# A routed expert layer: choices in quarters, lanes made one choice at a time, block facts shared with GpSimd, up products by halves of the slots

## The chip, the cores and the metric

The kernel runs on one core of a Trainium2 chip. The metric is device time in microseconds (us), the median over several executions. One execution was also profiled; the trace counts its times from the start of the profiled span.

## What is computed

A layer on 2 x 1024 tokens of width 256, in fp32: an expert layer with half weight, an attention layer, and the same expert layer again, each on normalised input and added to its input.

```python
x = x + 0.5 * _L0_ffn_ref(_layernorm(x, axis=-1), L0_ffn_Wg, L0_ffn_w1, L0_ffn_w2)
x = x + _L0_attn_ref(_layernorm(x, axis=-1), L0_attn_Wq, L0_attn_Wk, L0_attn_Wv, L0_attn_Wo)
x = x + 0.5 * _L0_ffn_ref(_layernorm(x, axis=-1), L0_ffn_Wg, L0_ffn_w1, L0_ffn_w2)
```

The change lies in the expert layer. Each of 2048 tokens chooses 2 of 8 experts; an expert takes its first 640 choices (C) in order of tokens:

```python
probs = jax.nn.softmax(xr @ Wg, axis=-1)
gate_vals, expert_idx = jax.lax.top_k(probs, K)
...
pos = jnp.sum((jnp.cumsum(oh, axis=0) - 1) * oh, axis=1)
kept = pos < C
...
dispatched = xr[dispatch_mask.reshape(-1) % S].reshape(E, C, d)
h = jax.nn.relu(jnp.einsum('ecd,edf->ecf', dispatched, w1))
expert_out = jnp.einsum('ecf,efd->ecd', h, w2)
```

## The kernel before

The function `ffn` is built twice, for the first and the third line above; its names end in `_a` and `_b`. It writes one instruction list for each engine by hand, and semaphores order them. Tokens lie in 16 row tiles of 128. Matrix products of fp32 are made of three: each factor is split into a rounded part (`hi`, made by ScalarE) and the rest (`lo`, made by VectorE), and TensorE adds hi*hi, hi*lo and lo*hi.

**Routing.** ScalarE scales the rows, TensorE turns each tile and multiplies it by the gate's weights, four tiles to a PSUM bank (`lbank`). VectorE copies the logits, takes the maxima (`top`) and their indices (`topi`), makes one-hots and counts, in two halves of eight tiles. A prefix sum on VectorE and two matmuls give each of the 4096 choices its position. The choices lie as 32 columns (`CHOICES`) on 128 partitions. A position is divided into a block of 128 slots (40 blocks, `BLOCKS`: five to an expert) and a lane in it.

**Learning the rows.** For each column a matmul with the lane one-hots (`lanes`, 128 x 128, bf16) and the facts (`facts`, 40 blocks times a number) adds up, in the bank `learn`, which token stands in each slot. Fact 0 is the block's indicator, fact 1 the indicator times the lane (ScalarE), fact 2 times the tile's base (VectorE), facts 3 to 5 are three bf16 parts of the gate weight. The first three (`ROWFACTS`) are learnt ahead of the experts (line 377), the weights inside the first expert's up product. ScalarE copies the sums, VectorE makes `row_in` and `row_out` of them (lines 626 to 632), then the gate weights (635 to 644) and facts 3 to 5 (646). GpSimd then gathers the rows of an expert from DRAM by indirect DMA, five tiles of 128 rows (`ROWTILES`, line 312), and later adds results to the output in the same way (320).

**Experts.** TensorE turns the gathered rows in three groups (tiles 0 and 1, 2 and 3, 4; `TURNS`, line 396). ScalarE and VectorE split them into `xthi` and `xtlo`. `up_product` (412) makes 16 tiles of 128 hidden units by 320 slots in four banks; for each of eight groups of hidden units (f) it goes through both halves of the slots (c):

```python
pe.wait_ge(xtlo_ok, NT * (e + 1))
pe.wait_ge(w1lo_ok, KD * (e + 1))
for f in range(KF):
    for c in range(2):
        i = 2 * f + c
```

ScalarE applies relu (`hhi`, 508), VectorE takes the rest (`hlo`, 664), and `down_tile` (431) makes five tiles of results. The first expert stands ahead of a loop over the other seven; in the loop the turns of an expert lie between the down tiles of the one before.

Of the kernel before, what the change touches and what calls it, by code (L numbers as in the profile page):

```python
# [82 lines left out]
def ffn(nc, X, x_dram, Wg, w1, w2, xn_dram, acc, consts, out_dram, norm, tag):  # L83
# [11 lines left out]
    with ExitStack() as ctx:  # L95
# [10 lines left out]
        HT = TILES // 2  # L106
# [50 lines left out]
        learnt = sb("learnt", [P, FACTS, BLOCKS], F32)  # L157
# [45 lines left out]
        learnt_ok = sem("learnt_ok")  # L203
        s_idx = sem("s_idx")
# [27 lines left out]
        FIRST_BANKS = [up[3], turn, up[2]]  # L232
# [16 lines left out]
        WEIGHTS_AFTER = 2  # L249
# [54 lines left out]
        def _(pool):  # L304
# [32 lines left out]
        def _(pe):  # L337
# [43 lines left out]
            def learn_weights():  # L381
                pe.wait_ge(facts_ok, 5)
                pe.wait_ge(learnt_ok, 1)
# [53 lines left out]
            for i in range(NT):  # L437
                turn_rows(0, i, FIRST_BANKS[i])
# [12 lines left out]
        def _(act):  # L451
# [44 lines left out]
            def copy_learnt(i, first, n):  # L496
                act.wait_ge(learn_ok, i + 1)
                act.copy(learnt[:, first:first + n, :], learn[:, first * BLOCKS:(first + n) * BLOCKS].rearrange(
                    "p (f b) -> p f b", f=n)).then_inc(learnt_ok, 1)

            def relu(e, f):
                for c in range(2):
                    i = 2 * f + c
# [14 lines left out]
            def up_part(e):  # L518
                for f in range(KF):
                    relu(e, f)  # L520
                    split_w2(e, f)
                    if isinstance(e, int) and e == 0 and f == WEIGHTS_AFTER + 1:
                        copy_learnt(1, ROWFACTS, FACTS - ROWFACTS)
# [4 lines left out]
            for i in range(NT):  # L528
# [18 lines left out]
        def _(dve):  # L547
# [18 lines left out]
            for half in range(2):  # L566
                a, b = half * HT, (half + 1) * HT
# [10 lines left out]
                for k in range(TOPK):  # L578
                    step(dve.tensor_tensor(onehot[:, k, a:b, :], iota[:, a:b, :],
                                           expert[:, k, a:b].rearrange("p (t o) -> p t o", o=1).to_broadcast(  # L580
                                               [P, HT, EXPERTS]), ALU.is_equal), k == TOPK - 1)
# [38 lines left out]
            dve.tensor_tensor(fact(2), fact(0), spread(tile_base[:, :], BLOCKS), ALU.mult).then_inc(facts_ok, 1)  # L620
            for c in range(1, LP):
                make_lanes(c)


            dve.wait_ge(learnt_ok, 1)
            dve.tensor_tensor(nidx[:, 0, :], learnt[:, 1, :], learnt[:, 2, :], ALU.add).then_inc(s_idx, 1)
            dve.tensor_scalar(nidx[:, 2, :], learnt[:, 0, :], -1.0, 1.0, ALU.mult, ALU.add).then_inc(s_idx, 1)
            dve.wait_ge(s_idx, 2)
            dve.tensor_copy(row_in[:, :], nidx[:, 0, :]).then_inc(rows_ok, 1)
            dve.tensor_tensor(nidx[:, 2, :], nidx[:, 2, :], spare[:, :], ALU.mult).then_inc(s_idx, 1)  # L630
# [28 lines left out]
            def rest_relu(e, f):  # L659
                for c in range(2):  # L660
                    i = 2 * f + c
# [6 lines left out]
            def add_weights():  # L668
                dve.wait_ge(learnt_ok, 2)
                dve.tensor_tensor(nidx[:, 1, :], learnt[:, 3, :], learnt[:, 4, :], ALU.add).then_inc(s_idx, 1)  # L670
                dve.wait_ge(s_idx, 4)
                dve.tensor_tensor(rscale[:, :], nidx[:, 1, :], learnt[:, 5, :], ALU.add).then_inc(rows_ok, 1)

            def up_part(e):
                for f in range(KF):
                    rest_relu(e, f)
                    rest_w2(e, f)
                    if isinstance(e, int) and e == 0 and f == WEIGHTS_AFTER + 1:
                        add_weights()

            for i in range(NT):
# [1004 lines left out]
```

## Time and profile before

| | |
|---|---|
| median of 3 executions | 957.82 us (957.67 to 958.02) |
| profiled execution: its time, its span | 955.32 us, 953.1 us |
| TensorE busy (matmuls) | 842.5 us, 88% of the span |
| VectorE busy | 545.0 us, 57% |
| ScalarE busy | 476.4 us, 50% |
| GpSimd busy | 248.0 us, 26% |
| mean granted clock of TensorE | 0.923 of full speed |

The busy share of an engine is over the whole span and hides that stages differ. PE is TensorE (PEld its weight loads), DVE VectorE, ACT ScalarE, POOL GpSimd. A number such as L412 is a line of the kernel before.

### The profile page before, as it was taken

Reading aid. Unit: us, or ns where it says so; the run is one execution under the profiler, and the core shown is the slowest. Engines: PE = TensorE matmul, PEld = TensorE weight load, DVE = VectorE, ACT = ScalarE, POOL = GpSimd, SP = SyncE. Lnnn points to the kernel's source line nnn. Section 1 sums busy time; section 2 is a strip of 40 time slices with the busy share of each in tenths; the row PEclk is TensorE's granted clock in tenths of the full one; section 3 lists DMA queues with packets and bytes.
Section 4 is the critical chain, followed back from the end, with each engine's and each line's share of the span. In section 5 each row is a group of like instructions: output and inputs, shape, how many; then the busy total and the mean of one; then the engine's idle time right before and its main releaser. Section 6 shows DMA issues by size and latency. Waiting matters only on the chain. (4 is left out here: it accounts for less than half of the span.)

```text
span 953.1 us, 18103 instructions
## 1 busy us (share of the span) xinstructions
PE 842.5 (88%) x6604; PEld 707.7 (74%) x6604; DVE 545.0 (57%) x1281; ACT 476.4 (50%) x1057; POOL 248.0 (26%) x210
## 2 busy tenths in 40 slices
PE   6379999999994698899999999887379999999993
PEld 6369999999994576545555554367279999999993
DVE  6754565444640667878888885047754465444640
ACT  6134455444541341167777777836134455444540
POOL 0034334543313164000000000000135334553322
PEclk9999999999998686599999999986579999999997
DMA  9315544554413649412223000006415543554414
GB/s 321 125 51 133 122 93 90 137 134 125 78 21 66 190 121 241 100 31 43 52 53 102 3 3 2 1 0 210 148 51 134 126 101 88 124 138 127 77 17 116
DMA packets 61178, 92.76 MB, mean 97 GB/s; under 512 B 8376, under 2 KB 49976, under 8 KB 60152
## 3 DMA queue, kind: packets, MB, share of 16 engines
q1 hardware_dynamic: 45768, 71.12, 24.9%
q0 software_dynamic: 15360, 20.98, 13.6%
q8 instruction: 31, 0.51, 0.2%
q14 instruction: 19, 0.16, 0.1%
HBM read 68.62 MB, written 27.53 MB: 101 GB/s over the span
## 5 line engine op out<-in xcount | busy, mean ns | idle before, releaser
L1226 DVE TENSOR_REDUCE a_piecemax<-a_ring 128x1 f32<-128x512 f32 (+1 forms) x256 | 149.2, 647 | 11.8 <-PE a_ring L1197 5.5
L1443 ACT ACTIVATE a_probs<-bank 128x512 f32<-128x512 f32 (+1 forms) x256 | 126.0, 579 | 24.7 <-PE bank L1185 13.6
L1197 PE MATMUL a_ring<-kt,qt 50*128 50x512 f32 (+3 forms) x384 | 126.8, 449 | 3.4 <-DMA qt<-q_parts 2.7
L1360 PE MATMUL bank<-qt,kt 52*128 52x512 f32 (+1 forms) x256 | 101.1, 467 | 5.7 <-ACT a_probs L1443 3.7
L664 DVE SCALAR_TENSOR_TENSOR hlo_a<-up_a,hhi_a 128x320 fp32r<-128x320 f32 x128 | 62.9, 491 | 75.6 <-ACT hhi_a L508 72.6
L664 DVE SCALAR_TENSOR_TENSOR hlo_b<-up_b,hhi_b 128x320 fp32r<-128x320 f32 x128 | 62.9, 491 | 75.1 <-ACT hhi_b L508 72.0
L320 POOL DMA_INDIRECT accumulated<-ysb_a,row_out_a x40 | 62.9, 1572 | 129.5 <-ACT ysb_a L516 105.2
L320 POOL DMA_INDIRECT accumulated<-ysb_b,row_out_b x40 | 62.8, 1571 | 129.0 <-ACT ysb_b L516 105.3
L431 PE MATMUL down_a<-w2hi_a,hhi_a 128*128 128x256 f32 x320 | 92.3, 288 | 0.0
L431 PE MATMUL down_b<-w2hi_b,hhi_b 128*128 128x256 f32 x320 | 92.3, 288 | 0.0
L431 PE MATMUL down_a<-w2lo_a,hhi_a 128*128 128x256 f32 x320 | 90.6, 283 | 0.0
L431 PE MATMUL down_a<-w2hi_a,hlo_a 128*128 128x256 f32 x320 | 90.6, 283 | 0.0
L431 PE MATMUL down_b<-w2hi_b,hlo_b 128*128 128x256 f32 x320 | 90.5, 283 | 0.0
L431 PE MATMUL down_b<-w2lo_b,hhi_b 128*128 128x256 f32 x320 | 90.5, 283 | 0.0
L1360 PEld LDWEIGHTS bank<-qt,kt 52*128 52x128 f32 x256 | 45.1, 189 | 50.9 <-ACT a_probs L1443 36.2
L412 PE MATMUL up_a<-xthi_a,w1hi_a 128*128 128x320 f32 x256 | 80.4, 314 | 0.9 <-DVE xtlo_a L656 0.9
L412 PE MATMUL up_b<-xthi_b,w1hi_b 128*128 128x320 f32 x256 | 80.1, 313 | 0.9 <-DVE xtlo_b L656 0.9
L412 PE MATMUL up_a<-xtlo_a,w1hi_a 128*128 128x320 f32 x256 | 80.1, 313 | 0.0
L412 PE MATMUL up_a<-xthi_a,w1lo_a 128*128 128x320 f32 x256 | 80.0, 312 | 0.0
L412 PE MATMUL up_b<-xthi_b,w1lo_b 128*128 128x320 f32 x256 | 79.8, 312 | 0.0
L412 PE MATMUL up_b<-xtlo_b,w1hi_b 128*128 128x320 f32 x256 | 79.8, 312 | 0.0
L1376 PE MATMUL bank<-a_probs,a_vg 128*32 128x512 f32 (+3 forms) x768 | 79.6, 501 | 0.2 <-ACT a_probs L1440 0.2
(274 smaller groups left out, 2088.6 us busy)
## 6 DMA issues: line engine op xcount, KB each, us to landing
w1raw_a<-in_L_ffn_w SPq DMA_DIRECT2D x8, 1024.0 KB, 6.2
w2raw_a<-in_L_ffn_w SPq DMA_DIRECT2D x8, 1024.0 KB, 5.5
w1raw_b<-in_L_ffn_w SPq DMA_DIRECT2D x8, 1024.0 KB, 6.2
w2raw_b<-in_L_ffn_w SPq DMA_DIRECT2D x8, 1024.0 KB, 5.5
qt<-q_parts SPq DMA_DIRECT2D x16, 256.0 KB, 5.3
X<-in_L_attn_x SPq DMA_DIRECT2D x4, 512.0 KB, 5.7
normalised<-xn_a SPq DMA_DIRECT2D x4, 512.0 KB, 12.1
X<-accumulated SPq DMA_DIRECT2D x4, 512.0 KB, 5.8
```

What stands on the lines that cost most here:

```text
L320: pool.indirect_dma_start(out=acc[:, :], out_offset=bass.IndirectOffsetOnAxis(ap=row_out[:, e * ROWTILES + r:e * ROWTILES + r + 1], axis=0 ...
L412: mm = pe.matmul(o, w[:, k, f * P:(f + 1) * P], x[:, a:a + HALFCAP], start=(n == 0), stop=(n == 3 * KD - 1))
L431: mm = pe.matmul(o, h[:, f, r * P:(r + 1) * P], w[:, f, :], start=(n == 0), stop=(n == 3 * KF - 1))
L664: dve.scalar_tensor_tensor(hlo[:, f, a:a + HALFCAP], up[i % 4][:, 0:HALFCAP], 0.0, hhi[:, f, a:a + HALFCAP].bitcast(F32), ALU.max, ALU.sub ...
L1197: mm = pe.matmul(bank[:, at * w:(at + 1) * w], self.qt[lane:lane + MROWS, 2 * m + q, i * P:(i + 1) * P], self.kt[lane:lane + MROWS, m, k0: ...
L1226: dve.tensor_reduce(self.piecemax[:, par, p, i:i + 1, k0 // BANK], self.ring[use % len(self.ring)][:, 0:w], AX.X, ALU.max, negate=True).th ...
L1360: mm = pe.matmul(bank[:, 0:w], keys, qt[lane:lane + KROWS, 2 * n + p, q0:q0 + w], start=True, stop=True, skip_group_check=True)
L1376: mm = pe.matmul(oT[2 * HD * hh:2 * HD * (hh + 1), q0 - c * BANK:q0 - c * BANK + w], vg[:, n % 2, j, :], probs[r % NPROBS][:, hh, 0:w], st ...
L1443: act.activation(to[:, p, par, :], score[k % SCORES][:, 0:w], ACT.Exp).then_inc(expd, 1)
```

## The change

- The choices (maxima, indices, one-hots, counts) are taken in four quarters of four tiles, not in two halves. The rest of the first expert's w1 is made after the second quarter, as it was after the first half.
- `lanes` are made one choice at a time, by a scalar comparison with a per-partition scalar on a 128 x 128 tile, 32 in all, in place of four operations that compare two tensors for eight choices each.
- Fact 2 (times the tile's base) is divided by quarters of the choices: GpSimd makes three, VectorE the last. ScalarE's fact 1 is made in four quarters. TensorE waits for each quarter apart (`bases_ok`, `facts_ok`).
- The sums of the row facts are read from the bank by VectorE, without ScalarE's copy, with `row_in` first. GpSimd's first gathers wait for `row_in` alone (`rows_ok` 1).
- An up product goes through all hidden units for the first half of the slots, then for the second (in every expert). The first half waits for two of the three turns. In the first expert the third turn stands behind the fourth up tile, in the bank `down1`, and the weights are learnt behind the sixth tile as before. The waits of the down product for `hlo` go by halves.

```diff
@@ GpSimd
+            pool.wait_ge(s_block, 1)
+            for c in range(LP - 1):
+                a, b = c * LC, (c + 1) * LC
+                pool.tensor_tensor(facts[:, a:b, 2, :], facts[:, a:b, 0, :], tile_base[:, a:b].rearrange(
+                    "p (c o) -> p c o", o=1).to_broadcast([P, LC, BLOCKS]), ALU.mult).then_inc(bases_ok, 1)
             pool.wait_ge(s_xnout, 16 * LNG)
-            pool.wait_ge(rows_ok, 2)
+            pool.wait_ge(rows_ok, 1)
             gather(0)
             gather(1)
+            pool.wait_ge(rows_ok, 2)
@@ TensorE
                     if first == 0:
                         pe.wait_ge(lanes_ok, c + 1)
-                        if c == 0:
-                            pe.wait_ge(facts_ok, 2)
+                        if c == LP - 1:
+                            pe.wait_ge(lanes_ok, LP + 1)
+                        else:
+                            pe.wait_ge(bases_ok, c + 1)
+                        pe.wait_ge(facts_ok, c + 1)
...
             def up_product(e):
-                pe.wait_ge(xtlo_ok, NT * (e + 1))
+
                 pe.wait_ge(w1lo_ok, KD * (e + 1))
-                for f in range(KF):
-                    for c in range(2):
-                        i = 2 * f + c
+                for c in range(2):
+                    pe.wait_ge(xtlo_ok, NT * e + (2, NT)[c])
+                    for f in range(KF):
+                        i = KF * c + f
...
-                    if isinstance(e, int) and e == 0 and f == WEIGHTS_AFTER:
-                        learn_weights()
+                        if isinstance(e, int) and e == 0 and i == LAST_TURN_AFTER:
+                            turn_rows(0, NT - 1, FIRST_BANKS[NT - 1])
+                        if isinstance(e, int) and e == 0 and i == WEIGHTS_AFTER:
+                            learn_weights()
...
+                if r in (0, 2):
+
+                    pe.wait_ge(hlo_ok, NH * e + (KF if r == 0 else NH))
                 for f in range(KF):
                     if r == 0:
-                        pe.wait_ge(hlo_ok, NH * e + 2 * (f + 1))
                         pe.wait_ge(w2lo_ok, KF * e + f + 1)
...
@@ ScalarE
-            act.activation(facts[:, :, 1, :], facts[:, :, 0, :], ACT.Copy, scale=lane[:, :]).then_inc(facts_ok, 1)
-            copy_learnt(0, 0, ROWFACTS)
-            for i in range(NT):
+            for c in range(LP):
+                a, b = c * LC, (c + 1) * LC
+                act.activation(facts[:, a:b, 1, :], facts[:, a:b, 0, :], ACT.Copy, scale=lane[:, :]).then_inc(facts_ok, 1)
+            for i in range(2):
                 split_rows(0, i, FIRST_BANKS[i])
@@ VectorE
-            for half in range(2):
-                a, b = half * HT, (half + 1) * HT
+            for quarter in range(LNG):
+                a, b = quarter * LNT, (quarter + 1) * LNT
...
-                if half == 0:
+                if quarter == LNG // 2 - 1:
                     for k in range(KD):
                         rest_w1(0, k)
...
             def make_lanes(c):
-                dve.tensor_tensor(lanes[:, c * LC:(c + 1) * LC, :], lane_iota[:, :].rearrange(
-                    "p (o s) -> p o s", o=1).to_broadcast([P, LC, P]), at_lane[:, c * LC:(c + 1) * LC].rearrange(
-                    "p (c o) -> p c o", o=1).to_broadcast([P, LC, P]), ALU.is_equal).then_inc(lanes_ok, 1)
-
-            make_lanes(0)
+                for j in range(c * LC, (c + 1) * LC):
+                    made = dve.tensor_scalar(lanes[:, j, :], lane_iota[:, :], at_lane[:, j:j + 1], None, ALU.is_equal)
+                made.then_inc(lanes_ok, 1)
...
+            sums = lambda f: learn[:, f * BLOCKS:(f + 1) * BLOCKS]
+            dve.wait_ge(learn_ok, 1)
+            dve.tensor_copy(nidx[:, 1, :], sums(2)).then_inc(s_idx, 1)
+            dve.wait_ge(s_idx, 1)
+            dve.tensor_tensor(row_in[:, :], nidx[:, 1, :], sums(1), ALU.add).then_inc(rows_ok, 1)
+            dve.tensor_tensor(nidx[:, 0, :], nidx[:, 1, :], sums(1), ALU.add).then_inc(s_idx, 1)
+            dve.scalar_tensor_tensor(nidx[:, 2, :], sums(0), 0.0, spare[:, :], ALU.is_equal, ALU.mult).then_inc(s_idx, 1)
             dve.wait_ge(s_idx, 3)
             dve.tensor_tensor(row_out[:, :], nidx[:, 0, :], nidx[:, 2, :], ALU.add).then_inc(rows_ok, 1)
```

VectorE's list from the block's indicator to the row numbers was, in the first block:

```order
L610 TENSOR_TENSOR facts_a<-block_iota_a,at_block_a 128x32x40 [waits s_vec]
L614 TENSOR_TENSOR lanes_a<-lane_iota_a,at_lane_a 128x1024
L620 TENSOR_TENSOR facts_a<-facts_a,tile_base_a 128x32x40 [waits s_block_a]
L614 TENSOR_TENSOR lanes_a<-lane_iota_a,at_lane_a 128x1024 x3
L626 TENSOR_TENSOR nidx_a<-learnt_a 128x40 [waits learnt_ok_a]
L627 TENSOR_SCALAR nidx_a<-learnt_a 128x40
L629 CAST row_in_a<-nidx_a 128x40 [waits s_idx_a]
L630 TENSOR_TENSOR nidx_a<-nidx_a,spare_a 128x40
L632 TENSOR_TENSOR row_out_a<-nidx_a 128x40 [waits s_idx_a]
```

The same stretch of VectorE's list is now (line numbers are the changed kernel's):

```order
L631 TENSOR_TENSOR facts_a<-block_iota_a,at_block_a 128x32x40 [waits s_vec]
L636 TENSOR_SCALAR lanes_a<-lane_iota_a,at_lane_a 128x128 x24
L642 TENSOR_TENSOR facts_a<-facts_a,tile_base_a 128x8x40 [waits s_block_a]
L636 TENSOR_SCALAR lanes_a<-lane_iota_a,at_lane_a 128x128 x8
L650 COPY nidx_a<-learn_a 128x40 [waits learn_ok_a]
L652 TENSOR_TENSOR row_in_a<-nidx_a,learn_a 128x40 [waits s_idx_a]
L653 TENSOR_TENSOR nidx_a<-nidx_a,learn_a 128x40
L654 SCALAR_TENSOR_TENSOR nidx_a<-learn_a,spare_a 128x40
L656 TENSOR_TENSOR row_out_a<-nidx_a 128x40 [waits s_idx_a]
```

Four large comparisons have become 32 small ones, three quarters of the tile-base product have left VectorE, and `row_in` stands two instructions behind the wait for the sums. GpSimd's list has three instructions ahead of its gathers that weren't there:

```order
L332 TENSOR_TENSOR facts_a<-facts_a,tile_base_a 128x8x40 [waits s_block_a]
L332 TENSOR_TENSOR facts_a<-facts_a,tile_base_a 128x8x40 x2
L314 DMA xe_a<-normalised,row_in_a 128x256 [waits s_xnout_a,rows_ok_a]
L314 DMA xe_a<-normalised,row_in_a 128x256 x4
L314 DMA xe_a<-normalised,row_in_a 128x256 [waits turned_a]
```

They wait for the block's indicator; the gathers behind them wait, as before, for the row numbers and the written rows. TensorE's list ahead of the first up product was:

```order
L396 MATMUL up_a<-identf_a,xe_a 128x128 [waits xe_in1_a,xe_in0_a]
L396 MATMUL up_a<-identf_a,xe_a 128x128 x3
L396 MATMUL turn_a<-identf_a,xe_a 128x128 [waits xtlo_ok_a,xe_in3_a,xe_in2_a]
L396 MATMUL turn_a<-identf_a,xe_a 128x128 x3
L396 MATMUL up_a<-identf_a,xe_a 128x128 [waits xe_in4_a]
L396 MATMUL up_a<-identf_a,xe_a 128x128
L412 MATMUL up_a<-xthi_a,w1hi_a 128x320 [waits w1lo_ok_a,xtlo_ok_a]
```

In the changed kernel the third turn (its wait for `xe_in4`) stands behind the fourth up tile; 24 matmuls lie between its place before and its place now, of which the first and the last three rows are shown:

```order
L409 MATMUL turn_a<-identf_a,xe_a 128x128 x3
L426 MATMUL up_a<-xthi_a,w1hi_a 128x320 [waits xtlo_ok_a,w1lo_ok_a]
...
L426 MATMUL up_a<-xthi_a,w1hi_a 128x320
L426 MATMUL up_a<-xtlo_a,w1hi_a 128x320
L426 MATMUL up_a<-xthi_a,w1lo_a 128x320
L409 MATMUL down_a<-identf_a,xe_a 128x128 [waits xe_in4_a]
L409 MATMUL down_a<-identf_a,xe_a 128x128
L426 MATMUL up_a<-xthi_a,w1hi_a 128x320 [waits hlo_ok_a]
```

The up product thus no longer has the fifth gather in front of it.

## Rows read from the trace of the kernel before

**Rows 1.** The page: engines, busy us, share of the span, instructions.

```profile
PE 842.5 (88%) x6604; PEld 707.7 (74%) x6604; DVE 545.0 (57%) x1281; ACT 476.4 (50%) x1057; POOL 248.0 (26%) x210
```

**Rows 2.** Chain that ended last, second block: start us, us, engine, tile, line, count.

```profile
677.26 1.49 DVE facts_b L610
...
684.75 0.99 PE learn_b L377 x8
...
694.37 3.57 DMA xe_b<-normalised,row_in_b
...
699.60 7.08 PE up_b L412 x36
...
720.10 0.44 PE turn_b L396 x4
...
726.72 0.22 PE turn_b L396 x2
...
732.69 14.08 PE up_b L412 x96
```

**Rows 3.** Timeline of VectorE, 670 to 678 us: start, us, instruction, count, idle before.

```profile
670.88 0.19 DVE L571 COPY logits_b<-down_b 128x32 f32<-128x32 f32 x1 [3.25 <-PE down_b L350]
671.10 0.64 DVE L574 MAX8 top_b<-logits_b 128x8 f32<-128x8 f32 x8
671.78 0.09 DVE L576 MATCH_VALUE_LOAD topi_b<-top_b,logits_b 128x8 f32 x1
...
672.80 0.16 DVE L576 FIND_INDEX8 topi_b<-top_b,logits_b 128x8 uint32<-128x8 f32 x1
...
673.90 0.23 DVE L588 CAST countb_b<-count_b 128x128 bf16<-128x128 f32 x1
674.05 0.42 DVE L589 TENSOR_TENSOR_SCAN upto_b<-restart_b,count_b 128x128 f32<-128x128 f32 x1
...
674.71 0.28 DVE L591 TENSOR_TENSOR shifted_b<-logits_b,top_b 128x128 f32<-128x128 f32 x1
...
676.32 0.18 DVE L600 TENSOR_SCALAR rounded_b<-pos_b 128x32 f32<-128x32 f32 x1
676.41 0.17 DVE L601 TENSOR_SCALAR outside_b<-pos_b 128x32 f32<-128x32 f32 x1
```

**Rows 4.** Timeline of the projection stage: VectorE and GpSimd, two stretches.

```profile
334.07 0.17 DVE L53 TENSOR_SCALAR p_nwt<-p_veps 128x4 f32<-128x4 f32 x1
...
342.42 3.79 POOL L872 TENSOR_TENSOR p_rot<-p_terms 128x512 f32<-128x512 f32 x3
...
343.81 1.17 DVE L53 TENSOR_SCALAR p_nwt<-p_veps 128x4 f32<-128x4 f32 x1
```

**Rows 5.** GpSimd's groups by shape: count, busy us, mean ns, idle before.

```profile
L1329 POOL TENSOR_TENSOR attended<-a_orow,a_rsum 128x256 f32<-128x256 f32 x16 | 9.9, 620 | 212.6 <-DVE a_rsum L1467 212.6
```

**Rows 6.** Timelines of VectorE and GpSimd in the second block, 686 to 694 us.

```profile
686.72 0.20 DVE L632 TENSOR_TENSOR row_out_b<-nidx_b 128x40 uint32<-128x40 f32 x1
...
687.75 1.05 POOL L312 DMA_INDIRECT xe_b<-normalised,row_in_b  x1 [62.13 <-DVE row_out_b L632]
...
688.95 4.29 DVE L646 TENSOR_TENSOR facts_b<-facts_b,wpart_b 128x1280 bf16<-128x1280 bf16 x3
689.11 2.18 POOL L312 DMA_INDIRECT xe_b<-normalised,row_in_b  x1 [0.30 <-issue]
691.59 1.08 POOL L312 DMA_INDIRECT xe_b<-normalised,row_in_b  x1 [0.30 <-issue]
692.97 1.10 POOL L312 DMA_INDIRECT xe_b<-normalised,row_in_b  x1 [0.30 <-issue]
```

**Rows 7.** Timeline of the second turn of the first expert, second block.

```profile
696.03 1.09 PE L396 MATMUL turn_b<-identf_b,xe_b 128*128 128x128 f32 x4 [1.69 <-DMA xe_b<-normalised,row_in_b]
...
697.77 0.69 DVE L656 TENSOR_TENSOR xtlo_b<-turn_b,xthi_b 128x512 fp32r<-128x512 f32 x1 [2.08 <-ACT xthi_b L494]
```

**Rows 8.** Windows: busy us of each engine, granted clock, DMA share, GB/s.

```profile
699.60:702.90 3.30, 3.30 (x12) 3.30 (x13) 0.49 (x1) 0.44 (x1) 2.69 (x3) 0.50 0.26 77
```

More of the change, by code:

```diff
@@ L230, in ffn @@
         NT = len(TURNS)
-        FIRST_BANKS = [up[3], turn, up[2]]
+        FIRST_BANKS = [up[3], turn, down[1]]
         def turned_view(bank, i):
@@ L494, in split_rows, with copy_weights, relu @@
                 act.copy(part(xthi[:, :], i), turned_view(bank, i)).then_inc(xthi_ok, 1)
[L496 to L503, printed above, removed]
+            def copy_weights():
+                act.wait_ge(learn_ok, 2)
+                act.copy(learnt[:, :, :], learn[:, ROWFACTS * BLOCKS:FACTS * BLOCKS].rearrange(
+                    "p (f b) -> p f b", b=BLOCKS)).then_inc(learnt_ok, 1)
+            def relu(e, n):
+                for i in (2 * n, 2 * n + 1):
+                    c, f = divmod(i, KF)
                     act.wait_ge(up_ok, NH * e + i + 1)
@@ L518, in up_part @@
             def up_part(e):
[L519 to L523, printed above, removed]
+                for n in range(KF):
+                    relu(e, n)
+                    if isinstance(e, int) and e == 0 and n == LAST_TURN_AFTER // 2:
+                        split_rows(0, NT - 1, FIRST_BANKS[NT - 1])
+                    split_w2(e, n)
+                    if isinstance(e, int) and e == 0 and n == WEIGHTS_AFTER // 2 + 1:
+                        copy_weights()
             act.wait_ge(s_block, 1)
[L526 to L528 removed]
+            for c in range(LP):
+                a, b = c * LC, (c + 1) * LC
+                act.activation(facts[:, a:b, 1, :], facts[:, a:b, 0, :], ACT.Copy, scale=lane[:, :]).then_inc(facts_ok, 1)
+            for i in range(2):
                 split_rows(0, i, FIRST_BANKS[i])
@@ L613, in make_lanes @@
             def make_lanes(c):
-                dve.tensor_tensor(lanes[:, c * LC:(c + 1) * LC, :], lane_iota[:, :].rearrange(
-                    "p (o s) -> p o s", o=1).to_broadcast([P, LC, P]), at_lane[:, c * LC:(c + 1) * LC].rearrange(
-                    "p (c o) -> p c o", o=1).to_broadcast([P, LC, P]), ALU.is_equal).then_inc(lanes_ok, 1)
-            make_lanes(0)
-            dve.wait_ge(s_block, 1)
[L620 to L630, printed above, removed]
+                for j in range(c * LC, (c + 1) * LC):
+                    made = dve.tensor_scalar(lanes[:, j, :], lane_iota[:, :], at_lane[:, j:j + 1], None, ALU.is_equal)
+                made.then_inc(lanes_ok, 1)
+            for c in range(LP - 1):
+                make_lanes(c)
+            dve.wait_ge(s_block, 1)
+            dve.tensor_tensor(facts[:, CHOICES - LC:CHOICES, 2, :], facts[:, CHOICES - LC:CHOICES, 0, :],
+                              tile_base[:, CHOICES - LC:CHOICES].rearrange("p (c o) -> p c o", o=1).to_broadcast(
+                                  [P, LC, BLOCKS]), ALU.mult).then_inc(lanes_ok, 1)
+            make_lanes(LP - 1)
+            sums = lambda f: learn[:, f * BLOCKS:(f + 1) * BLOCKS]
[5 more added lines that the diff above has]
+            dve.scalar_tensor_tensor(nidx[:, 2, :], sums(0), 0.0, spare[:, :], ALU.is_equal, ALU.mult).then_inc(s_idx, 1)
             dve.wait_ge(s_idx, 3)
@@ L657, in rest_rows, with rest_relu @@
                                   ALU.subtract).then_inc(xtlo_ok, 1)
-            def rest_relu(e, f):
-                for c in range(2):
-                    i = 2 * f + c
+            def rest_relu(e, n):
+                for i in (2 * n, 2 * n + 1):
+                    c, f = divmod(i, KF)
                     dve.wait_ge(hhi_ok, NH * e + i + 1)
@@ L668, in add_weights @@
             def add_weights():
-                dve.wait_ge(learnt_ok, 2)
-                dve.tensor_tensor(nidx[:, 1, :], learnt[:, 3, :], learnt[:, 4, :], ALU.add).then_inc(s_idx, 1)
+                dve.wait_ge(learnt_ok, 1)
+                dve.tensor_tensor(nidx[:, 1, :], learnt[:, 0, :], learnt[:, 1, :], ALU.add).then_inc(s_idx, 1)
                 dve.wait_ge(s_idx, 4)
-                dve.tensor_tensor(rscale[:, :], nidx[:, 1, :], learnt[:, 5, :], ALU.add).then_inc(rows_ok, 1)
+                dve.tensor_tensor(rscale[:, :], nidx[:, 1, :], learnt[:, 2, :], ALU.add).then_inc(rows_ok, 1)
             def up_part(e):
[L675 to L678, printed above, removed]
+                for n in range(KF):
+                    rest_relu(e, n)
+                    if isinstance(e, int) and e == 0 and n == LAST_TURN_AFTER // 2:
+                        rest_rows(0, NT - 1, FIRST_BANKS[NT - 1])
+                    rest_w2(e, n)
+                    if isinstance(e, int) and e == 0 and n == WEIGHTS_AFTER // 2 + 1:
                         add_weights()
-            for i in range(NT):
+            for i in range(2):
                 rest_rows(0, i, FIRST_BANKS[i])
```

13 lines of the change are left out of this document (7 added, 6 removed).

## Prediction

> **What bounds the kernel now.** I read the page first, then the chain that ended last, then the timelines of the stretches in which TensorE stands in that chain and is not busy. The page says that TensorE is busy for 88% of the span [rows 1]. The chain then says where the other part is. Inside the loop over experts it is TensorE from end to end: an up product of 96 matmuls takes 14.08 us and the next step starts at once [rows 2], so whatever the change does to the order of those tiles can only cost there. But ahead of the first expert, between the gate's last logits at 670.88 [rows 3] and the first up product at 699.60 [rows 2], TensorE does almost nothing for 28.7 us, and the chain runs through VectorE, a short run of matmuls, GpSimd's gathers and their DMAs. The kernel has two such blocks (the names end in _a and _b); I work on the second, whose rows stand above; the first repeats them closely, so each gain counts twice.
>
> **The change, part by part**, in one block.
>
> *Quarters.* After the last logits VectorE used to take eight maxima and eight index searches, and now takes four of each. Eight maxima take 0.64, so each after the first adds about 0.07; eight pairs of value load and search start from 671.78 to 672.80 for seven steps, so 0.146 each [rows 3]. Four fewer of each: 0.28 + 0.58 = **0.86 us gained**, on the path. What the shorter one-hots save I leave out. The third quarter must then be done in VectorE's idle time ahead of 670.88, which is 3.25 us [rows 3]. A quarter costs about 2.05 by the same rows (copy, four maxima, four searches, four small operations), and dividing the first half in two delays what follows by some 0.6; that leaves 0.8 us of cover. Gone, it would eat the gain first.
>
> *Lanes and block facts.* The stage runs from the end of the block indicator, 677.26 + 1.49 = 678.75, to the start of the last eight learning matmuls at 684.75 [rows 2]: 6.0 us, all VectorE. Now VectorE makes 32 lane tiles of 128 one by one, with a per-lane scalar, 16-bit in and out, and one quarter (320 elements) of the tile-base product. No such scalar operation stands in the trace. Its nearest rows: a 32-element scalar operation leads to the next in 0.09 (676.32 to 676.41), a 128-element cast of fp32 in 0.15 (673.90 to 674.05) [rows 3]. These are the bounds, 2.9 and 4.8 us for 32. In bytes read the new one (256) lies between 128 and 512, so I take 0.11: 3.5 us. The quarter product is a quarter of 1.49 plus a little: 0.41. VectorE alone: 3.9 us.
>
> But three quarters of that product go to GpSimd, at the same time. A GpSimd product of 256 elements takes 620 ns [rows 5], so 320 take 0.775. The rows show what happens to VectorE meanwhile: in the projection, while three GpSimd products ran from 342.42 for 3.79 us, a four-element scalar operation that otherwise takes 0.17 took 1.17, until the second of them had ended [rows 4]. So VectorE's SBUF-only operation waits for the whole GpSimd instruction, and gets in between two of them. I therefore add GpSimd's three, less the 0.1 or so that each waiting operation has already spent: 3 x 0.67 = 2.0. Stage: 3.9 + 2.0 + 0.05 for the handover = 6.0 us, **gain 0.0** (0.6 gained to 1.3 lost over the bounds of the lane operation). ScalarE's quarters of the lane fact run beside it. TensorE's added waits have only the learning matmuls behind them, and the first three groups' inputs are there well before the last lane.
>
> *Row numbers.* ScalarE's copy goes, VectorE reads the sums from the bank, and GpSimd waits for row_in alone. From the last learning matmul at 684.75 + 0.99 = 685.74, row_out ended at 686.92 and the first gather started at 687.75, 0.83 later [rows 2, 6]. After: one copy and one sum, about 0.45, then 0.83: the first gather starts 1.28 after the matmuls instead of 2.01. That is not what the path gains, though, because of the next term.
>
> *The gathers.* The three weight products of line 646, started at 688.95, take 4.29 in all, 1.43 each. The second gather starts 0.16 after the first of them and takes 2.18, ending 691.29; the third ends 692.67 and the fourth 694.07 [rows 6]. Those ends lie 0.83 to 0.91 after the ends of the three products (690.38, 691.81, 693.24): a gather that starts during such a product waits for its end. The products move up only a little: row_in at 0.45, row_out starting at 0.67, then 2.23 from row_out's start to the first product as before [rows 6]: 2.90 after the matmuls. Now the second gather starts at 1.28 + 1.05 + 0.31 = 2.64, ahead of it by 0.26, and goes free; the third meets the first product and the fourth the second, so that the fourth ends at 2.90 + 2.86 + 0.86 = 6.62 instead of 694.07 - 685.74 = 8.33: **1.71 gained**. This is the trickiest term, since it hangs on 0.26 us.
>
> The Trainium skill ("SBUF — State Buffer", section Who interferes with whom) says that a two-input VectorE operation takes only the read side of the port pair that it shares with GpSimd, and infers that making DMA descriptors needs the write side; by that no gather would wait for a product, the fourth would end at about 6.1, and the sum below would be 949.8. The three ends just read disagree, so I go by them.
>
> *Halves of the slots.* The first eight up tiles need the first two turns only. Before, the fifth gather's data (694.37 + 3.57) and a third turn came first, and the product began at 699.60 [rows 2]. Now it begins behind the second turn: TensorE at 696.03, then ScalarE, then VectorE for 0.69 from 697.77 [rows 7], so 698.50 counted in the old times: **1.10 gained**. The third turn moves behind the fourth up tile, where its data have landed; its two transposes cost TensorE **0.22** [rows 2]. The second expert's gathers wait for this turn and so start some 6 us after the product's start, not at its start; five gathers of 1.25 and a landing of 3 end about 15 us after it, while the first turn that needs them came 20.5 after it (699.60 to 720.10) [rows 2]. Covered. A down tile's wait for the second half's remainders moves to the third down tile, two tiles later than they are made: no cost. The up product starts, as before, with 3.3 us at the clock of 0.50 (1.2 GHz) [rows 8]; a us more or less of that is worth half a us either way.
>
> **Sum** for a block: 0.86 + 0.0 + 1.71 + 1.10 - 0.22 = 3.45; two blocks 6.9 us. The profiled execution took 955.32 us (span 953.1), 2.5 below the median of the runs, 957.82. I expect 948.4 for such an execution and **950.9 us** against the median.
>
> **Rivals.**
> 1. *GpSimd and VectorE don't hold each other up here* (the lane operation is 16-bit and the row that I have is fp32). For: gathers and VectorE's work overlap freely once a gather is under way. Against: rows 4. The stage takes 4.0 instead of 6.0, a block gains 5.45, and the time is 946.9.
> 2. *The weight products catch the second gather.* If 0.26 us is lost on the way, it waits as before, and each block with this loses 1.43: 952.3 for one, 953.8 for both. For: the margin is smaller than the scatter of my estimates.
> 3. *The other side: 32 small instructions cost more than four large ones.* If a lane operation doesn't overlap the next and runs one element a cycle, it costs what a 128-element cast takes alone or more, 0.23 to 0.28 [rows 3]. With GpSimd's 2.0 the stage is 32 p + 2.5: it has eaten the other gains at p = 0.22, and the kernel is slower beyond doubt from p = 0.25; at 0.28 it is 961.8. Against: rows 3 show small operations following each other in 0.09 to 0.15. The Trainium skill ("VectorE: DVE Perf Modes", section on the TRN2 errata) holds that a VectorE operation on SBUF pays a fixed cost, measured there as some 150 cycles, and asks for tiles of 512 elements and more. An estimate by that page is 0.19 for each operation and 956.1 us; the starts in rows 3 bear out half of it at most.
> 4. *The quarters don't shorten the tail*, because the third is late: up to 0.86 a block back, 952.6.
>
> **How the numbers follow.** My forecast 0.52, rival 1 0.20, rival 2 0.18, rival 3 0.06, rival 4 and the gathers by the page's rule 0.04. Within the forecast the lane operation's bounds give 949.7 to 953.5. The range goes from a little under rival 1, 946.4, to the upper bound of the lane operation together with rival 2 in one block, 955.2. About 0.2%, 1.9 us, is what a measurement of this kernel can tell from no change. All cases but rival 3 gain more than that: faster 0.92, same 0.05, slower 0.03.
>
> **What would show it.** In the new profile: the last logits to the counts' cast about 0.9 shorter; 32 lane operations starting 0.11 apart but for three gaps of about 0.7 beside GpSimd's products; a second gather of 1 us, not 2; the first up matmul about 11.0 after the last learning matmul instead of 13.9; the third turn inside the up product without a wait ahead of it; an expert in the loop as long as before. I am wrong if lane operations are not slowed by GpSimd (rival 1) or start more than 0.2 apart (rival 3), if the second gather still takes 2 us, or if the loop's experts change.

## The result, and the profile after

The changed kernel took 954.35 us in the median of 20 runs (950.57 to 961.42), the kernel before 957.84 beside it (20 runs). The ratio is 0.9955, with a 95% interval of 0.9935 to 0.9974: 4.3 us faster, between 2.5 and 6.2 (the two medians alone lie 3.5 apart). Two more sets of 12 runs on other occasions gave 0.9985 (0.995 to 1.002) and 0.9964 (0.9937 to 0.999). The direction and the range of the prediction hold; the size does not: 6.9 us were forecast, and about four came.

The page's first part (engines, busy us, share of the span, instructions; before: [rows 1]) shows TensorE's 6604 matmuls as before, and 72 instructions more on VectorE:

```profile
PE 851.2 (89%) x6604; PEld 710.4 (74%) x6604; DVE 549.5 (57%) x1353; ACT 477.3 (50%) x1061; POOL 250.2 (26%) x216
```

The profiled execution of the changed kernel happens to be a long one (span 959.3, mean granted clock 0.912, against 953.1 and 0.923 before), so it has to be read by stages. Windows of that execution, from the first reload of the rows to the second block's statistics, and from there to the end (us, busy us and instructions of PE, PEld, DVE, ACT and POOL, granted clock, DMA share, GB/s):

```profile
304.04:655.61 351.57, 320.05 (x2664) 185.32 (x2664) 238.36 (x499) 202.38 (x428) 41.76 (x46) 0.86 0.26 66
655.61:959.30 303.69, 265.01 (x1970) 261.97 (x1970) 155.46 (x427) 137.41 (x317) 104.14 (x83) 0.90 0.45 114
```

The same two windows of the kernel before:

```profile
305.44:647.08 341.64, 310.84 (x2664) 182.97 (x2664) 239.11 (x499) 201.79 (x428) 41.80 (x46) 0.89 0.27 68
647.08:953.10 306.02, 265.54 (x1970) 262.07 (x1970) 152.88 (x391) 137.26 (x315) 103.00 (x80) 0.89 0.45 113
```

The first window is attention, which the change does not touch: the same 2664 matmuls, 9.9 us longer at a lower granted clock. That is the scatter of single executions and no effect of the change: in two more traces of the changed kernel the same stretch took 347.7 and 340.9 us. The second window is the second block: 306.02 before, 303.69 now, 2.33 us gained. The first block, up to the reload, went from 305.44 to 304.04, 1.40 gained.

Now the steps of the second block. VectorE's timeline, from the last logits to the last lanes (start, us, instruction, count, idle before):

```profile
679.48 0.19 DVE L592 COPY logits_b<-down_b 128x32 f32<-128x32 f32 x1 [0.93 <-PE down_b L360]
681.57 0.23 DVE L609 CAST countb_b<-count_b 128x128 bf16<-128x128 f32 x1
684.93 1.49 DVE L631 TENSOR_TENSOR facts_b<-block_iota_b,at_block_b 128x1280 bf16<-128x1280 f32 x1
686.34 5.54 DVE L636 TENSOR_SCALAR lanes_b<-lane_iota_b,at_lane_b 128x128 bf16<-128x128 f16 x24
691.80 0.48 DVE L642 TENSOR_TENSOR facts_b<-facts_b,tile_base_b 128x320 bf16<-128x320 bf16 x1
692.21 1.38 DVE L636 TENSOR_SCALAR lanes_b<-lane_iota_b,at_lane_b 128x128 bf16<-128x128 f16 x8
```

TensorE's learning matmuls in the same stretch, each group started by the eighth lane of its quarter:

```profile
689.34 0.98 PE L390 MATMUL learn_b<-facts_b,lanes_b 128*128 128x120 bf16 x8 [6.37 <-DVE lanes_b L636]
690.64 0.98 PE L390 MATMUL learn_b<-facts_b,lanes_b 128*128 128x120 bf16 x8 [0.32 <-DVE lanes_b L636]
691.94 0.98 PE L390 MATMUL learn_b<-facts_b,lanes_b 128*128 128x120 bf16 x8 [0.32 <-DVE lanes_b L636]
693.68 0.96 PE L390 MATMUL learn_b<-facts_b,lanes_b 128*128 128x120 bf16 x8 [0.77 <-DVE lanes_b L636]
```

From the last logits (the start of their copy) to the counts' cast it is 2.09 where it was 3.02 [rows 3]. From the block indicator's end (686.42) to the last learning group (693.68) it is 7.26 where it was 6.00 [rows 2]. The groups tell why: they start 1.30 apart, so eight lanes take 1.30 and one takes 0.1625, not 0.11; and the first eight took from 686.42 to about 689.3, some 1.6 us more than the others. GpSimd's timeline shows what ran then, and the gathers:

```profile
686.50 2.08 POOL L332 TENSOR_TENSOR facts_b<-facts_b,tile_base_b 128x320 bf16<-128x320 bf16 x3 [52.41 <-DVE facts_b L631]
695.94 1.05 POOL L314 DMA_INDIRECT xe_b<-normalised,row_in_b  x1 [7.36 <-issue]
697.29 0.98 POOL L314 DMA_INDIRECT xe_b<-normalised,row_in_b  x1 [0.30 <-issue]
698.58 1.33 POOL L314 DMA_INDIRECT xe_b<-normalised,row_in_b  x1 [0.30 <-issue]
700.21 1.10 POOL L314 DMA_INDIRECT xe_b<-normalised,row_in_b  x1 [0.31 <-issue]
```

The three products ran while the first lanes were made. Taken one by one, the second, third and fourth lane operation lasted 0.77, 0.76 and 0.76 us, each until 0.05 after the end of one of these products, and the others 0.24 to 0.25: these are the three gaps that the prediction named, with starts 0.68 to 0.69 apart.

The first gather starts 1.30 after the last learning matmul (694.64), the second takes 0.98 and not 2.18 [rows 6], and the fourth ends 6.67 after those matmuls. The chain of the same block (start, us, engine, tile, line, count), to be held against [rows 2]:

```profile
703.03 1.10 PE turn_b L409 x4
705.61 5.17 PE up_b L426 x24
710.77 0.22 PE down_b L409 x2
710.99 1.76 PE up_b L426 x12
...
738.78 14.08 PE up_b L426 x96
```

The up product starts 10.97 after the last learning matmul (before: 699.60 - 685.74 = 13.86), the third turn stands inside it without a wait, and an expert of the loop takes 14.08 as before. So the gain is in the two stretches ahead of the experts, and one stage in them became longer.

### The profile page after: what moved, and what is told of

The parts are those of the page before. It is cut to its first block and busy times, and to the rows that moved or that the text cites. A ratio compares the mean times of both kernels' runs of the same rounds, so it can differ in the third digit from the quotient of the medians.

```text
span 959.3 us, 18117 instructions
## 1 busy us (share of the span) xinstructions
PE 851.2 (89%) x6604; PEld 710.4 (74%) x6604; DVE 549.5 (57%) x1353; ACT 477.3 (50%) x1061; POOL 250.2 (26%) x216
## 5 line engine op out<-in xcount | busy, mean ns | idle before, releaser
L1386 PE MATMUL bank<-qt,kt 52*128 52x512 f32 (+1 forms) x256 | 104.8, 486 | 4.7 <-ACT a_probs L1469 2.6
L1402 PE MATMUL bank<-a_probs,a_vg 128*32 128x512 f32 (+3 forms) x768 | 84.8, 529 | 0.0
L1223 PEld LDWEIGHTS a_ring<-kt,qt 50*128 50x128 f32 x384 | 70.3, 208 | 13.5 <-DVE a_piecemax L1252 6.9
```

The lines of the kernel that those rows point to most:

```text
L1223: mm = pe.matmul(bank[:, at * w:(at + 1) * w], self.qt[lane:lane + MROWS, 2 * m + q, i * P:(i + 1) * P], self.kt[lane:lane + MROWS, m, k0: ...
L1386: mm = pe.matmul(bank[:, 0:w], keys, qt[lane:lane + KROWS, 2 * n + p, q0:q0 + w], start=True, stop=True, skip_group_check=True)
L1402: mm = pe.matmul(oT[2 * HD * hh:2 * HD * (hh + 1), q0 - c * BANK:q0 - c * BANK + w], vg[:, n % 2, j, :], probs[r % NPROBS][:, hh, 0:w], st ...
```

## The experiments

Times of 12 runs of one kernel scatter by some 10 us, so the verdicts on a step are taken from the stages of the second block, and only the larger sums from the times and from the two blocks together (the span without attention).

**The changed kernel again**, twice.

> The changed kernel itself, run again as the anchor for the three beside it. The theory that the change is worth what its stages show in the profile (+0.93, -1.26, +1.66, +1.2, -0.2 us in the second block, 2.4 in all and the same in the first) expects a ratio to the kernel before of about 0.995, 4 to 5 us. The rival that part of the gain is lost outside the two blocks expects 0.997 or more.

> The changed kernel once more, as the anchor for this call. Expected: 954.4 us as in its first 20 runs, ratio to before 0.9955; the rival is the 0.9985 of its second runs.

Measured: 0.9985 (0.995 to 1.002) and 0.9964 (0.9937 to 0.999). The intervals overlap with that of the first 20 runs; weighted by their widths the three make 0.9963, some 3.6 us. Plain medians scatter more: that of the changed kernel lay 1.3 us above that of the kernel before in the first of these sets, and 3.0 below in the second. The rows repeat: in the last of these executions the lanes stage is 7.27 and the up product starts 11.1 after the last learning matmul. The two blocks together take 611.5 us in the one trace of the kernel before and 607.7, 608.7 and 607.6 in the three of the changed kernel, 2.8 to 3.9 less, which is about what the times show. Outside the blocks there is only attention, 341.6 us before and 351.6, 347.7 and 340.9 after; one kernel's own executions differ by more there than a loss would be, and none is seen.

**Four large lane operations again.**

```diff
-            for c in range(LP - 1):
-                a, b = c * LC, (c + 1) * LC
-                pool.tensor_tensor(facts[:, a:b, 2, :], facts[:, a:b, 0, :], tile_base[:, a:b].rearrange(
...
-                for j in range(c * LC, (c + 1) * LC):
-                    made = dve.tensor_scalar(lanes[:, j, :], lane_iota[:, :], at_lane[:, j:j + 1], None, ALU.is_equal)
+                dve.tensor_tensor(lanes[:, c * LC:(c + 1) * LC, :], lane_iota[:, :].rearrange(
...
+            dve.tensor_tensor(fact(2), fact(0), spread(tile_base[:, :], BLOCKS), ALU.mult).then_inc(bases_ok, 1)
```

> Only the lanes stage goes back: four large comparisons, the tile-base product whole on VectorE, nothing on GpSimd. Theory (the forecast missed by the lanes stage alone): the stage from the end of the block indicator to the last group of learning matmuls falls from 7.26 to 6.0 us, everything behind it moves up by 1.26 in each block, and the kernel is 2.5 us faster than the changed one, ratio to before about 0.993. Rival (what is missing was lost elsewhere, in the clock at the start of the up products or in the stages that the change doesn't touch): the stage may shorten, but the time stays at that of the changed kernel.

VectorE's and TensorE's timelines of this kernel:

```profile
678.02 1.49 DVE L624 TENSOR_TENSOR facts_b<-block_iota_b,at_block_b 128x1280 bf16<-128x1280 f32 x1
681.97 3.49 DVE L628 TENSOR_TENSOR lanes_b<-lane_iota_b,at_lane_b 128x1024 bf16<-128x1024 f16 x3
685.51 0.98 PE L383 MATMUL learn_b<-facts_b,lanes_b 128*128 128x120 bf16 x8 [0.15 <-DVE lanes_b L628]
```

The stage is 685.51 - 679.51 = 6.00, and the ratio to the kernel before 0.9945 (0.9906 to 0.9985): 5.3 us gained, against 3.6 to 4.3 with the change whole. The stage is what the theory gave. The time alone does not tell 2.5 us from nothing, since the intervals overlap. A good part of the scatter goes with the granted clock, though. One straight line for all timed runs (time against the mean granted clock, with a level for each kernel) falls 6.8 us for 0.01 of clock, and at equal clock this kernel is 2.9 us below the changed one (1.8 to 4.0). That is a rough reading, since the mean clock depends a little on how long TensorE idles. The traces say the same: the two blocks together take 604.9 us, 2.7 to 3.9 less than in the three traces of the changed kernel, where the theory gave 2.5; part of the surplus is in the first block, where the opening matmuls of the up product ran at half pace for 3.6 us and in the changed kernel for 5.4 to 5.7. Both readings speak against the rival.

**Lanes one by one, without GpSimd.** As above, but the 32 lane operations stay.

```diff
-            for c in range(LP - 1):
+            make_lanes(0)
+            dve.wait_ge(s_block, 1)
+            dve.tensor_tensor(fact(2), fact(0), spread(tile_base[:, :], BLOCKS), ALU.mult).then_inc(bases_ok, 1)
+            for c in range(1, LP):
                 make_lanes(c)
```

> The 32 lane operations stay, but GpSimd's three products go; VectorE makes the whole tile-base product (1.49 us) between the first eight lanes and the rest. Theory (GpSimd's products hold VectorE up for about 0.55 us each): the first eight lanes take 1.30 like the other groups, not 2.96, and the stage is 32 x 0.1625 + 1.49 + 0.05 = 6.75 us, 0.5 less than in the changed kernel. Rival (the first lanes are slow for a reason of their own, such as the operand just written): they still take about 3.0, and the stage is 7.26 + 1.0 = 8.3 us.

VectorE's and TensorE's timelines:

```profile
674.97 1.49 DVE L624 TENSOR_TENSOR facts_b<-block_iota_b,at_block_b 128x1280 bf16<-128x1280 f32 x1
676.38 1.38 DVE L629 TENSOR_SCALAR lanes_b<-lane_iota_b,at_lane_b 128x128 bf16<-128x128 f16 x8
677.68 1.48 DVE L634 TENSOR_TENSOR facts_b<-facts_b,tile_base_b 128x1280 bf16<-128x1280 bf16 x1
679.08 3.98 DVE L629 TENSOR_SCALAR lanes_b<-lane_iota_b,at_lane_b 128x128 bf16<-128x128 f16 x24
683.12 0.98 PE L383 MATMUL learn_b<-facts_b,lanes_b 128*128 128x120 bf16 x8 [0.32 <-DVE lanes_b L629]
```

The first eight lanes now take 1.30 (676.38 to 677.68) like the rest, and the stage is 683.12 - 676.46 = 6.66. The slow start of the lanes was GpSimd's doing, and three quarters of the product cost VectorE more on GpSimd (1.6 us) than in its own hands: there the whole takes 1.40 (677.68 to 679.08) and a quarter took 0.41, so three quarters are 1.0, and the difference is the 0.6 by which the stage is shorter. The ratio is 0.9943 (0.9904 to 0.9983), and the two blocks together take 606.3 us.

**What a lane operation costs.** Both on the kernel without GpSimd's products: once with each operation cut in two halves of 64 elements, once with bf16 input.

```diff
+                    for h in range(0, P, P // 2):
+                        made = dve.tensor_scalar(lanes[:, j, h:h + P // 2], lane_iota[:, h:h + P // 2],
+                                                 at_lane[:, j:j + 1], None, ALU.is_equal)
```

> The kernel without GpSimd's products (32 lane operations, the tile-base product whole on VectorE), with each lane operation cut into two of 64 elements. If a lane operation of 128 elements (0.1625 us from start to start) is one element a cycle and a small fixed part, two of 64 take little more: about 0.10 each, 0.19 to 0.20 a choice. Rival (a fixed cost that the size hardly changes): 0.16 each, 0.32 a choice, and the stage is 5 us longer.

VectorE's timeline:

```profile
678.27 2.42 DVE L630 TENSOR_SCALAR lanes_b<-lane_iota_b,at_lane_b 128x64 bf16<-128x64 f16 x16
680.61 1.48 DVE L636 TENSOR_TENSOR facts_b<-facts_b,tile_base_b 128x1280 bf16<-128x1280 bf16 x1
```

Sixteen halves take 2.34, 0.146 each. The expectation failed and its rival holds nearly whole: 64 elements more cost 0.016 us, so the fixed part is 0.1625 - 2 x 0.016 = 0.13. The stage is 10.81, 4.15 longer than with whole tiles. The operation is cheap by the element and dear by the piece.

The second edit:

```diff
-        lane_iota = sb("lane_iota", [P, P], F16)
+        lane_iota = sb("lane_iota", [P, P], BF16)
```

> The kernel without GpSimd's products, with the lane numbers that are compared held as bf16 in place of fp16 (0 to 127 are exact in both). If fp16 input keeps the comparison from a faster mode, the operations start closer than 0.1625 apart, as the 0.11 of the prediction had it, and the stage falls from 6.66 to about 5.0. Rival (the form of the input makes no difference): 0.1625 as before.

VectorE's timeline:

```profile
675.10 1.39 DVE L629 TENSOR_SCALAR lanes_b<-lane_iota_b,at_lane_b 128x128 bf16<-128x128 bf16 x8
676.40 1.48 DVE L634 TENSOR_TENSOR facts_b<-facts_b,tile_base_b 128x1280 bf16<-128x1280 bf16 x1
```

Eight in 1.30 again. Whether the input is fp16 or bf16 changes nothing.

**Weight products later.**

```diff
+            rest_rows(0, 0, FIRST_BANKS[0])
+            weight_fact(0)
+            rest_rows(0, 1, FIRST_BANKS[1])
+            weight_fact(1)
+            weight_fact(2)
```

> The three weight products of 1.43 us are moved behind the third and fourth gathers: one after the remainder of the first turn, two after that of the second. Theory (a gather that starts during such a product waits until it has ended): the third gather takes 0.98 instead of 1.33, the fourth ends at about 6.2 us after the last learning matmul instead of 6.67, the up product starts at 10.5 instead of 10.97, and the kernel gains 0.5 us in each block, 0.9 in all. Rival A (gathers don't wait for products): third and fourth gathers as before, no gain. Rival B: the products now hold the remainders of the first up tiles, TensorE waits for them at the fifth tile, and the kernel loses up to 1 us in each block.

GpSimd's and TensorE's timelines:

```profile
688.00 0.95 POOL L314 DMA_INDIRECT xe_b<-normalised,row_in_b  x1 [0.30 <-issue]
689.26 0.95 POOL L314 DMA_INDIRECT xe_b<-normalised,row_in_b  x1 [0.30 <-issue]
692.32 1.09 PE L409 MATMUL turn_b<-identf_b,xe_b 128*128 128x128 f32 x4 [1.56 <-DVE xtlo_b L680]
```

Third and fourth gather take 0.95 (1.33 and 1.10 in the changed kernel), and the fourth ends 6.15 after the learning matmuls (684.06): gathers do wait for products. But the up product starts at 10.83, not 10.5, since the second turn now waits for the remainder of the first, a wait that had been covered. The ratio, 0.998 (0.9943 to 1.0018), shows no gain, and 0.3 us would not show.

**Gathers that wait for both row numbers.**

```diff
-            pool.wait_ge(rows_ok, 1)
+            pool.wait_ge(rows_ok, 2)
             gather(0)
```

> The changed kernel, but GpSimd's first gathers wait for row_out as before, 0.44 us after row_in. The second gather then starts at about 3.1 us after the last learning matmul, 0.1 behind the start of the first weight product. Theory (a gather that starts during a product waits for its end): the second gather takes about 2.2 us, the fourth ends at 8.1 to 8.2 instead of 6.67, and the up product starts at 12.4 instead of 10.97. Rival (the gathers go free once the row numbers come earlier, whatever stands on VectorE): everything moves by 0.44 only, the fourth ends at 7.1 and the up product starts at 11.4.

GpSimd's timeline:

```profile
688.71 1.05 POOL L314 DMA_INDIRECT xe_b<-normalised,row_in_b  x1 [7.82 <-issue]
690.07 2.19 POOL L314 DMA_INDIRECT xe_b<-normalised,row_in_b  x1 [0.30 <-issue]
...
693.94 1.09 POOL L314 DMA_INDIRECT xe_b<-normalised,row_in_b  x1 [0.30 <-issue]
```

The first product stands at 689.91, 0.16 ahead of the second gather, which takes 2.19. The fourth ends 8.07 after the learning matmuls (686.96), and the up product starts at 12.56. A start 0.44 later cost 1.6: the theory holds, and so does the prediction's sense that this term hung on a fraction of a microsecond.

**All three turns first.** The third turn and its splits on ScalarE and VectorE stand ahead of the up product again.

```diff
-            for i in range(2):
+            for i in range(NT):
                 turn_rows(0, i, FIRST_BANKS[i])
...
-                for c in range(2):
-                    pe.wait_ge(xtlo_ok, NT * e + (2, NT)[c])
+                pe.wait_ge(xtlo_ok, NT * (e + 1))
+                for c in range(2):
```

> The changed kernel, with all three turns ahead of the first up product again, which waits for all of them; the order by halves of the slots stays. The term of the prediction: the up product starts 1.1 us later, at about 12.1 after the last learning matmul, and has 0.22 less inside it. Rival (the second turn's remainder is late anyway): it starts less than 0.3 later.

TensorE's timeline:

```profile
701.38 0.69 PE L409 MATMUL down_b<-identf_b,xe_b 128*128 128x128 f32 x2 [1.26 <-DMA xe_b<-normalised,row_in_b]
703.09 0.61 PE L426 MATMUL up_b<-xthi_b,w1hi_b 128*128 128x320 f32 x1 [1.01 <-DVE xtlo_b L676]
```

It starts 12.62 after the last learning matmul (690.47), 1.65 later than in the changed kernel and not 1.1. With the gathers earlier, the fifth's data are what TensorE waits for; the two terms are worth 2.89 together, and the share of each depends on which is undone.

**Choices in halves.**

```diff
-            for quarter in range(LNG):
-                a, b = quarter * LNT, (quarter + 1) * LNT
+            for quarter in range(2):
+                a, b = quarter * 2 * LNT, (quarter + 1) * 2 * LNT
```

> The changed kernel, with the choices taken in two halves of eight tiles again. The term of the prediction: from the start of the last logits copy to the counts' cast 3.0 us instead of 2.09. Rival (VectorE has no cover for the third quarter, so nothing was gained by it): the cast ends as late after the gate's last matmul as in the changed kernel.

VectorE's timeline:

```profile
679.61 0.19 DVE L592 COPY logits_b<-down_b 128x32 f32<-128x32 f32 x1 [3.26 <-PE down_b L360]
682.64 0.23 DVE L609 CAST countb_b<-count_b 128x128 bf16<-128x128 f32 x1
```

3.03 us, against 2.09 with quarters, whose third had left 0.93 of idle time. The term stands.

**Two versions from these.** The first has the four large lane operations, the products later and, in the first expert, no wait for the first turn's remainder (`turn_rows`):

```diff
-                if bank is turn:
+                if bank is turn and not isinstance(e, int):
```

> The changed kernel with the four large lane comparisons, the weight products moved behind the third and fourth gathers, and without TensorE's wait for the first turn's remainder ahead of the second turn of the first expert, which went to another bank. Theory: the lanes stage gives 1.26 us a block, the gathers end 0.5 earlier, and with the wait gone the up product starts at 10.4 to 10.5 us after the last learning matmul (10.83 with the wait): 1.8 us a block, 3.6 in all faster than the changed kernel, ratio to before 0.991 to 0.993. Rival (VectorE's product between the two remainders holds the second one): the up product still starts at 10.8, and the ratio is that of the four lanes alone.

The chain:

```profile
672.99 1.49 DVE facts_b L624
...
680.48 0.99 PE learn_b L383 x8
...
689.55 1.10 PE turn_b L402 x4
692.13 5.83 PE up_b L419 x24
```

Lanes stage 6.00, up product at 692.13 - 681.47 = 10.66, short of the 10.5: the second turn now waits for its data. The ratio is 0.9934 (0.9901 to 0.9966), 6.3 us faster than the kernel before. At equal clock, as above, it lies 2.9 us (1.9 to 4.0) under the changed kernel; its stages give 1.26 + 0.31 a block, 3.1 in all, and its two blocks together take 605.7 us. It is clearly faster than the kernel before, and by these readings than the changed one, though the plain intervals of the two overlap. The four lanes alone (604.9) do as well within what the runs can tell.

The second takes part of the tile-base product to ScalarE:

```diff
+            for j in range(CHOICES - 14, CHOICES):
+                act.activation(facts[:, j, 2, :], facts[:, j, 0, :], ACT.Copy, scale=tile_base[:, j:j + 1]).then_inc(facts_ok, 1)
```

> The kernel of the best run (four large lane comparisons, weight products later, no wait for the first turn's remainder), with 14 of the 32 columns of the tile-base product made by ScalarE, one column of 40 elements at a time, and 18 by VectorE in one. Theory: VectorE's product falls from 1.40 to 0.8, ScalarE's 14 columns at an estimated 0.2 end ahead of the third group of learning matmuls, and the stage is 5.4 in place of 6.0: 0.6 us a block, 1.2 in all. Rival: ScalarE's columns take 0.3 or more each, the third group waits for them, and the stage is 6.5 or longer.

ScalarE's timeline:

```profile
674.18 1.92 ACT L543 ACTIVATE facts_b<-facts_b,lane_b 128x320 bf16<-128x320 bf16 x4 [3.25 <-DVE facts_b L628]
676.00 3.15 ACT L545 ACTIVATE facts_b<-facts_b,tile_base_b 128x40 bf16<-128x40 bf16 x14
```

ScalarE's columns took 0.22 each and ended at 679.15, and the third group of matmuls started then: between theory and rival, 0.1 us gained. The ratio is 0.997 (0.9936 to 1.0005), but seven of its twelve runs had a mean clock of 0.910 to 0.912. At equal clock, as above, it lies 3.5 us (2.5 to 4.5) under the changed kernel, and its two blocks together take 604.9 us, as with the four lanes alone. A gain over those two versions isn't shown, nor a loss.

## Why the prediction was right in direction and short in size

- **Quarters**: 0.86 forecast, 0.93 measured, and 0.94 by undoing it. The cover was enough.
- **Lanes and block facts: the step that failed.** Forecast 0.0, measured 1.26 lost in each block. The sum was set up rightly and its main price was wrong: 32 x 0.1625 = 5.20 where 32 x 0.11 = 3.5 stood, 1.7 too little; GpSimd's products took about 1.6 and not 2.0 (0.52 for each and not 0.67, since a product of 320 elements took 0.69 and the held operation had its own 0.16 to spend). The bound was wrong too: 0.15 for a 128-element cast was taken as an upper end, and the operation lies above it. That the stage came out at 7.26, which is just what the prediction's upper bound gives (4.8 + 0.41 + 2.0 + 0.05), is luck: one price above its bound and one below its estimate cancel. The reason given, that the cost lies between two rows by its bytes, does not hold: cutting the tile in half saved a tenth. The Trainium skill ("VectorE: DVE Perf Modes", section on the TRN2 errata) has a fixed cost of some 150 cycles for such an operation; the estimate by it was 0.19, the runs here show 0.13 fixed and 0.1625 in all. It was nearer than the prediction, which allowed it half at most.
- **GpSimd's hold on VectorE** (rival 1 denied it): shown, by the three operations that end with GpSimd's products and by taking the products away.
- **Row numbers and gathers**: 1.71 forecast, the fourth gather's end moved from 8.33 to 6.67, 1.66. The margin of 0.26 on which it hung came out as 0.31 (697.29 against a first product at 697.60), and rival 2 did not come. That a gather waits for a product is shown from both sides: without products beside them gathers take 0.95, and 0.44 later they take 2.19. The Trainium skill ("SBUF — State Buffer", section Who interferes with whom) infers that a two-input operation leaves the making of DMA descriptors free, by which no gather would have waited; the measurement decides.
- **Halves of the slots**: together with the gathers 2.81 forecast, 2.89 measured (13.86 to 10.97); third turn 0.22, as forecast. The loop's experts did not change.
- **The sum**: 0.93 - 1.26 + 2.89 - 0.22 = 2.34 in the second block, where its window shows 2.33. In the first block only 1.40 of it arrived: its up product starts 2.09 earlier (54.61 against 56.70), the third turn costs 0.22, the gate's last logits came 0.23 later (28.32 against 28.09), and the matmuls at the start of the up product ran at half pace for longer, 5.7 us (from 54.61) against 4.7 (56.70 to 61.37), half of which is lost. So the two blocks of the profiled executions show 3.7 us, 3.2 short of the forecast's 6.9: the lanes account for 2.5, that half pace for some 0.5 and the logits for 0.2, which is 3.2 within the accuracy of these readings. The other two traces of the changed kernel show the same first block, 1.3 and 1.5 gained, with 5.7 and 5.4 us at half pace.
- **The range** held, but its upper end was made of other misses (lanes at their bound, and rival 2 in one block) than those that came; by the prediction's own terms it is 953.5 + 1.4 = 954.9 and not 955.2. That 954.35 lies inside is luck in part.

Open is what decides how long the first up product runs at half pace. Over the changed kernel and its versions above, the first 24 matmuls of the second block took 5.17 to 6.49 us, not in the order in which they started.

## What to carry to other kernels

One large operation that is cut into many small ones pays the fixed part of each: price the small one by its own spacing, and where the trace has no such row, don't let the bound be a different operation of like size. Work given to an engine that holds the giver up while it runs can cost the giver more than it saves (1.6 us for 1.0 here). A transfer that gets in ahead of a blocking operation by 0.3 us gains the whole block, so such terms are steps, not slopes.

## What the runs showed of the hardware

- A scalar comparison on VectorE, 16 bit in and out, follows the one before in 0.146 us for 64 elements and 0.1625 for 128.
- In the first block the up product's opening matmuls started 0.27 apart for 5.67 us and then 0.15. The window of that stretch in the changed kernel (columns as above) reads a granted clock of 1.00 (2.4 GHz), where the start of the second block's up product reads 0.50 (1.2 GHz) in the kernel before [rows 8] and 0.51 in the changed one (705.61 to 708.80), at the same 0.27 apart:

```profile
54.61:60.28 5.67, 5.67 (x21) 5.67 (x22) 1.34 (x4) 1.60 (x4) 0.00 (x0) 1.00 0.00 0
```

  The pace of the matmuls in the first block is that of the lower clock, and the record of the clock there does not show it.
